# Per-token attention products and sums: four pieces of 1024 elements in place of eight of 512

**Profiler page.** How to read it: one execution, slowest core, us unless ns; L and a number is a source line. 1 busy time by engine, 2 the same in 40 slices (tenths; PEclk the granted TensorE clock), 3 DMA queues, 4 the chain that set the end, 5 groups by cost and what they waited for, 6 DMA issues and landing times. The chain is left out here.

```text
span 532.7 us, 8951 instructions
## 1 busy us (share of the span) xinstructions
PE 422.3 (79%) x2372; PEld 313.2 (59%) x2372; DVE 468.6 (88%) x1018; ACT 304.2 (57%) x776; POOL 374.3 (70%) x336
## 2 busy tenths in 40 slices
PE   3332836998998989897889989698978898989985
PEld 2221515575766758474757667484747575758673
DVE  3999997899899999999999999999999999775462
ACT  3122624475574748575656748485756657667653
POOL 2885977959596968969596969789695969271010
PEclk9665769799798979899999989998999989999999
DMA  6610101010010001000000000010100000010000
GB/s 198 245 41 1 31 1 30 2 30 12 1 31 10 30 10 30 10 30 10 8 31 0 30 10 30 10 30 10 30 10 7 23 1 22 11 30 2 11 10 10
DMA packets 11827, 14.27 MB, mean 27 GB/s; under 512 B 2080, under 2 KB 10656, under 8 KB 11552
## 3 DMA queue, kind: packets, MB, share of 16 engines
q1 hardware_dynamic: 11808, 14.05, 8.3%
HBM read 11.95 MB, written 2.10 MB: 26 GB/s over the span
## 5 line engine op out<-in xcount | busy, mean ns | idle before, releaser
L816 POOL TENSOR_TENSOR qk_pr<-qk 128x512 f32<-128x512 f32 x119 | 158.9, 1361 | 12.5 <-ACT qk L585 12.5
L826 POOL TENSOR_TENSOR av_pr<-p_self,v_dt 128x512 f32<-128x512 f32 x122 | 160.5, 1333 | 0.0
L901 DVE TENSOR_REDUCE s_self<-qk_pr 128x32 f32<-128x512 f32 x128 | 85.0, 672 | 6.5 <-POOL qk_pr L816 3.2
L916 DVE TENSOR_REDUCE av_self<-av_pr 128x32 f32<-128x512 f32 x128 | 84.6, 673 | 1.4 <-POOL av_pr L826 1.2
L942 DVE TENSOR_SCALAR ex<-ex,ex_top 128x512 f32<-128x512 f32 x64 | 64.4, 1024 | 3.1 <-ACT ex L623 3.1
L841 POOL TENSOR_TENSOR rstd<-ve,neg_half 128x1 f32<-128x1 f32 x16 | 8.8, 551 | 82.9 <-DVE nm L1008 82.9
L427 PE MATMUL S<-q_blk,kT 128*128 128x512 f32 x128 | 64.2, 626 | 0.0
L408 PE MATMUL G<-wd_sb,hidT 128*128 128x256 f32 x256 | 58.2, 380 | 0.7 <-ACT hidT L585 0.7
L632 ACT ACTIVATE q_blk<-qT,h_mask 128x256 f32<-128x256 f32 x128 | 57.9, 506 | 0.5
L437 PE MATMUL U<-ex,v 128*17 128x128 f32 x512 | 24.5, 289 | 39.2 <-DVE ex L942 39.2
L408 PEld LDWEIGHTS G<-wd_sb,hidT 128*128 128x128 f32 x256 | 47.4, 190 | 7.3 <-ACT hidT L585 1.5
(11 more groups left out here) (170 smaller groups left out, 1172.9 us busy)
## 6 DMA issues: line engine op xcount, KB each, us to landing
xT_in<-xT_dram SPq DMA_DIRECT2D x16, 128.0 KB, 2.2
x_in<-x_dram SPq DMA_DIRECT2D x16, 128.0 KB, 2.3
ctxT_in<-ctxT_dram SPq DMA_DIRECT2D x16, 128.0 KB, 2.0
wgu_in<-wgu_dram SPq DMA_DIRECT2D x1, 2048.0 KB, 7.4
out_dram<-o_sb SPq DMA_DIRECT2D x16, 128.0 KB, 1.7
wd_sb<-wd_dram SPq DMA_DIRECT2D x1, 1024.0 KB, 9.4
wqkv_in<-wqkv_dram SPq DMA_DIRECT2D x2, 384.0 KB, 3.4
wo_sb<-wo_dram SPq DMA_DIRECT2D x2, 256.0 KB, 3.8
```

Source lines behind the costliest of these rows:

```text
L816: nc.gpsimd.tensor_tensor(*qk_factors(n), ALU.mult).then_inc(qk_prod, step_count(tQ, n, QK_HELP))
L826: nc.gpsimd.tensor_tensor(*av_factors(n), ALU.mult).then_inc(av_prod, step_count(tA, n, AV_HELP))
L901: nc.vector.tensor_reduce(s_self[:, PH * n:PH * n + PH], qk_pr[:, PH * n:PH * n + PH], AX, ALU.add).then_inc(qk_summed, 1)
L916: nc.vector.tensor_reduce(av_self[:, PH * n:PH * n + PH], av_pr[:, PH * n:PH * n + PH], AX, ALU.add).then_inc(av_summed, 1)
```

**Old kernel.**

- time, median of 3 runs: 536.03 us (535.02 to 537.31)
- span of the profiled execution: 532.7 us
- VectorE busy: 468.6 us, 88% (1018 instructions)
- TensorE matmul busy: 422.3 us, 79%
- GpSimd busy: 374.3 us, 70% (336 instructions)
- ScalarE busy: 304.2 us, 57%

**Computes.**

```python
def _L0_attn_ref(x, wq, wk, wv, wo, inv_freq):        # 16 heads of HD = 16
    q = apply_rope((x @ wq.T).reshape(b, s, H, HD), inv_freq)
    k = apply_rope((x @ wk.T).reshape(b, s, H, HD), inv_freq)
    v = (x @ wv.T).reshape(b, s, H, HD)
    scores = jnp.einsum('bshd,bstd->bsht', q, k) / jnp.sqrt(jnp.float32(HD))
    weights = jax.nn.softmax(scores, axis=-1)
    attn = jnp.einsum('bsht,bstd->bshd', weights, v)
    return attn.reshape(b, s, HIDDEN) @ wo.T

x = _layernorm(x + _L0_attn_ref(x, ...))
x = _layernorm(x + _L0_xattn_ref(x, ctx_2048, mask_BxS2_ik0, ...))   # across the 128 context tokens
x = _layernorm(x + _L0_ffn_ref(x, ...))                              # 8 experts, top 2
```

**Patch.**

`NPC`, the number of pieces, goes from 8 to 4, so that a piece has four heads and 1024 elements. GpSimd's list and VectorE's list are written anew for four products and four sums of each kind: a piece stands about where the first or the second of its two halves stood. `HELP` goes from pieces 0, 2 and 5 of eight to piece 0 of four.

```diff
-NPC = 8
+NPC = 4
 PH = H // NPC
 QK_HELP, AV_HELP = 3, 2
-HELP = (0, 2, 5)
+HELP = (0,)
@@ GpSimd
                 qk_piece(0)
                 qk_piece(1)
-                qk_piece(2)
...
-                qk_piece(3)
-                qk_piece(4)
+                qk_piece(2)
...
                     nc.gpsimd.tensor_tensor(rstd1[:], ve1[:], neg_half[:], ALU.pow).then_inc(pow1, 1)
                 av_piece(0)
-                qk_piece(5)
-                qk_piece(6)
-                av_piece(1)
+                qk_piece(3)
...
                     nc.gpsimd.tensor_tensor(rstdx[:], vex[:], neg_half[:], ALU.pow).then_inc(powx, 1)
-                qk_piece(7)
-                av_piece(2)
+                av_piece(1)
...
                     nc.gpsimd.tensor_tensor(x1b[:], x1[:], bet_sb[:], ALU.add).then_inc(x1b_done, 1)
-                av_piece(3)
-                av_piece(4)
-                av_piece(5)
+                av_piece(2)
...
                     nc.gpsimd.tensor_tensor(rstd3[:], ve3[:], neg_half[:], ALU.pow).then_inc(pow3, 1)
-                av_piece(6)
-                av_piece(7)
+                av_piece(3)
@@ VectorE
+                if tD is not None:
+                    dve.wait_ge(cu_done, tD + 1)
+
+                    nc.vector.reciprocal(c_rec[:].unsqueeze(2), uv[:, :, HD:VW]).then_inc(c_inverted, 1)
                 qk_sum(0)
-                if tD is not None:
-                    dve.wait_ge(cu_done, tD + 1)
-
-                    nc.vector.reciprocal(c_rec[:].unsqueeze(2), uv[:, :, HD:VW]).then_inc(c_inverted, 1)
-                qk_sum(1)
...
-                qk_sum(2)
...
-                qk_sum(3)
+                qk_sum(1)
...
-                av_sum(0)
...
-                qk_sum(4)
+                qk_sum(2)
...
-                qk_sum(5)
...
-                qk_sum(6)
...
-                qk_sum(7)
+                qk_sum(3)
...
-                av_sum(1)
+                av_sum(0)
...
-                av_sum(2)
...
-                av_sum(3)
+                av_sum(1)
...
                 clip(1)
...
-                av_sum(4)
-                av_sum(5)
+                av_sum(2)
                 clip(2)
                 clip(3)
...
-                av_sum(6)
...
-                av_sum(7)
+                av_sum(3)
```

More of the change, by code:

```diff
@@ L974, in step @@
                 tx = S1[:, 0:D]
-                qk_sum(0)
                 if tD is not None:
@@ L979, in step @@
                     nc.vector.reciprocal(c_rec[:].unsqueeze(2), uv[:, :, HD:VW]).then_inc(c_inverted, 1)
-                qk_sum(1)
+                qk_sum(0)
                 if tD is not None:
```

**Estimate beforehand.** The prediction took VectorE as the bound (468.6 of 532.7 us busy): 3.1 us of added waits against 1.2 us saved, 1.9 us per step, about 23 us over 12 fully overlapped steps. It forecast 558 us, between 536 and 578.

**Effect.** Run time went up by 6.1%.

| | before | after |
|---|---|---|
| time, median | 535.52 us (4 runs) | 567.77 us (566.94 to 568.60, 4 runs) |
| ratio to before | | 1.061, 95% interval 1.058 to 1.065 |
| span of the profiled execution | 532.7 us | 564.8 us |
| VectorE busy / idle | 468.6 / 64.1 us | 479.5 / 85.3 us |
| TensorE matmul busy | 422.3 us | 429.9 us |

A forecast was written before the change was run, and what follows sets the result against it.

The forecast's parts named there:

- the added waits for products: VectorE operations falling into a GpSimd piece: 2.5 hits per step wait up to 1.26 us longer, 3.1 us in all.
- the saving by merged sums: VectorE's sums: eight fewer per step save at most 1.2 us, 19.5 us over the kernel; true gain likely nearer half.
- A piece of 1024 takes about 2.6 us: GpSimd's products: 512 elements take 1.35 us, and 512 more add about 1.26 us.
- The delay of the cross attention's output by the late clips: Late clips on VectorE also delay TensorE's U and the next step's ctxn; no size given, left in the range.
- The strongest way to the other side: GpSimd done earlier, operations meet fewer pieces, total wait unchanged: 0.6 to 1.2 us per step gained, about 524 us; faster: 0.13.

**Why the prediction was right, and what it mis-sized.**

It forecast 558 us, between 536 and 578; the kernel took 567.8, against 535.5 before. The direction and the mechanism were right. One term of the sum, the added waits for products, was too harsh, the saving by merged sums was too favourable, and a third, VectorE's idle time, was missing; that the number comes out within 10 us is in part luck, since these errors partly cancel.

**Main cause.** GpSimd's products grew from 1.35 us to about 2.5 us (means 2.51 us for the q-by-k products and 2.43 for the weights-by-v products), and VectorE operations that collide with a product wait for its end. Cutting only GpSimd's products back to 512 elements, with everything else as changed, brought the time from 567.8 to 542.2 us: 25.5 of the 32 us. Over the ten operations of a step that show such waits (four clips, s_sub, xT_lo, r_one, attn, r_two, w_half) the recorded time sums to 169.1 us in the changed kernel and to 144.1 us with the short products: 25.0 us, the same amount. VectorE's idle time is about the same in the two (85.3 and 87.3 us).

**A piece of 1024 takes about 2.6 us, from a product of 512 and an addition of 256.** Right: 2.5.

**2.5 operations per step wait the full 1.26 us longer, 3.1 us.** Right in the three places where it happens: s_sub +0.98, the two late clips together +0.98, r_two about +1.07 in a typical step, 3.0 us. Too harsh as the change of the whole, for the count looked only at the losers. A new length also shifts where VectorE and GpSimd meet: w_half went from 1.21 us to 0.23 in the same step, since the burst of products was over by then, and xT_lo from 942 to 651 ns on average. Over all ten operations the recorded time rose from 149.6 us to 169.1, that is 1.2 us per step and not 3.1; against the kernel with the same new order and short products it is 25.0 us, 1.6 per step. attn, which the prediction took at the 1.56 us of one step, takes 0.41 us in most steps of both kernels: in the steps compared it starts within 0.1 us of the end of one product of the burst, if the products of a burst are taken as equally long.

**Fewer sums save at most 1.2 us per step, likely half of that.** Half was right where products are long: cutting the sums back to 512 costs 8.9 us there (576.7 against 567.8 us), 0.56 us in each of 16 steps. Where products are short it costs nothing that can be measured (540.8 and 544.1 against 542.2 us): outside the ten operations VectorE is busy 9.7 us less with merged sums there, but the ten operations record 6.0 us more (144.1 against 138.1 us), attn above all (1031 ns on average against 659). The recorded duration falls from 2 x 672 to 1214 ns per pair, 130 ns, but consecutive records overlap: two sums of 512 are 1.20 us from start to next start, one of 1024 is 1.13. The prediction named the overlap and still set the full 1.2 us in its sum, which made the result too favourable by about 0.7 us per step.

**What the sum lacked.** The new lists take independent sums out from between dependent instructions. The second norm's scale comes from GpSimd (`rstdx`), and a sum of 0.67 us stood between its request and its use; now VectorE idles there in every step, 0.34 us in a typical one, 7.0 us in all against 0.8. A sum in front of the product that forms the second half of the experts' hidden values, hid (QB), is gone too, and VectorE idles 0.78 us there, until ScalarE's scaling of QB is finished (310.93 us; hid starts at 311.02): 12.2 us in all against 3.2. VectorE's idle time rose from 64.1 to 85.3 us, 1.3 us per step, two thirds of the 32 us if it is read by itself. With both lengths back at 512 and only the order and the helped pieces as changed VectorE idles 84.3 us, so the idle time comes from there and not from the lengths; yet that kernel took 540.8 and 544.1 us, only 7 to 10 more than the 534.2 beside it. The idle time must not be added up for itself: there it is partly repaid by fewer collisions, 138.1 us in the ten operations instead of 149.6. The delay of the cross attention's output by the late clips, which the prediction left in its range, is small: VectorE waits for it 4.4 us in all instead of 1.9.

So 32 us are about 25.5 us from the longer products and 8 us (542.2 against 534.2, with short products and merged sums) from the new order less what the merged sums save; the two come from comparisons beside different runs of the kernel before, hence the sum that is about 1 us over. The split depends on the path: with short sums the longer products cost 34.3 us (576.7 against 542.45, the mean of 540.8 and 544.1), and merging the sums then gives 8.9 back.

**The strongest way to the other side: the total wait stays and 0.6 to 1.2 us per step is gained.** It didn't come. GpSimd did finish earlier in its burst and some operations met it no more, but this repaid only a part.

**The mechanism.** That these are waits for GpSimd and not VectorE's own work is shown by leaving nearly all of the multiplication out: s_sub falls to 415 ns, r_two to 209 ns, xT_lo to 397 ns, the kernel before from 534.3 to 467.4 us and the changed one to 478.0, so that 10.5 us of the 32 remain. It is shown at one operation by moving s_sub to a place where GpSimd is idle: in a typical step it takes 0.41 us instead of 2.42, and the kernel is 12.1 us faster (of the 2.0 us, 1.11 go to a wait for the experts' sum that the long s_sub had hidden). The sums, which read one SBUF operand, keep their duration beside running products and without them (1214 and 1212 ns).

The Trainium skill says in "SBUF — State Buffer", section "Who interferes with whom", that VectorE and GpSimd share one pair of SBUF ports, that the pair is held exclusively for a whole instruction, that a VectorE instruction with two SBUF inputs contends with a GpSimd instruction that reads SBUF, that `tensor_scalar` can enter a mode that takes both ports, and that `tensor_reduce` never contends on this chip. By these sentences s_sub, attn, r_two and the clip should wait where they meet a product and the sums should not. The traces agree: s_sub takes 2155 ns on average against 432 with the products cut, r_two 1612 against 209, the clip 1224 against 540, the sum 1214 against 1212. For attn the averages don't show it (523 against 622 ns, the latter with one instruction of 3.69 us), but single steps do: 1.56 us in one of the kernel before, 0.41 in most.

The same skill says in "VectorE: DVE Perf Modes", section "The TRN2 errata — SBUF-src ops pay a fixed extra latency per instruction", that one large tile pays a fixed cost once which many small ones pay each, and gives 58 cycles at 0.96 GHz, but about 150 cycles as measured on a single operation. Estimates from that page are 60 and 156 ns per merged pair of sums. The traces show 70 ns from start to start and 130 ns by the recorded durations, which lies between them, the first near the smaller figure. What the page names as a reason for long tiles is thus small here beside what the long GpSimd instruction costs its neighbour.

What stays open: how the 7 to 10 us of the order divide between the new waits, the new places of the collisions and the shorter list of helped pieces at the start. No run changed these one by one. In the profiled execution at 540.8 us the stretch up to the fourth s_sub is 2.1 us longer than in the kernel before, the twelve full steps 1.8 us and the rest 2.5 us.

**What to carry to other kernels.**

Where VectorE is the bottleneck and GpSimd works beside it, the length of GpSimd's instructions is a cost to VectorE even if GpSimd has time to spare: look for VectorE instructions whose mean lies far above what their size explains (here 923 ns for 8 elements) and set their ends beside the ends of GpSimd's. The two sides of a producer and consumer needn't be cut alike: with merged sums and short products this kernel took 542.2 us, with merged products and short sums 576.7. When pieces are merged, each place where one stood between a request and its use should be looked at for the wait that it had covered.

**What the runs showed of the hardware.**

- Waits for GpSimd's products stand in the records as VectorE's busy time. With the products cut to 16 elements the ten operations record 67.1 us instead of 149.6, and the kernel before takes 467.4 us instead of 534.3. What the collisions alone cost is not separated: the products themselves are gone too, TensorE is by then busy in nine tenths or more of most slices, and its granted clock over the twelve full steps is 1.00 instead of 0.94.
- The wait is also a cost for GpSimd, if a small one: a product of 1024 takes 2.35 us where VectorE works on sums and gates, and 2.53 us in the burst beside the clips (7.58 us for three).
- A single small operation can meet a long instruction once and pay it whole: at the start of the changed kernel the subtraction that forms `bo_lo`, 256 elements, took 3.84 us (43.35 to 47.19), against 0.42 before and 0.43 with the products cut. GpSimd's instruction beside it is no merged product but a subtraction over 2048 elements (`wgu_lo`, 42.20 to 46.91), which is in the kernel before as well; there a product that VectorE computes itself met it and took 3.81 us.
